# A four-layer state-space kernel: the recurrence step reordered with D*u as a 17th state, and the tail computed from tokens with x loaded in pieces

**Profile.** The page is one execution under the profiler, slowest core; times in us unless marked ns, Lnnn a source line. Parts: engine busy times, 40 slices in busy tenths (PEclk is TensorE's granted clock), DMA queues, the critical chain, the costliest instruction groups (busy, mean ns, idle before and its releaser), DMA issues. The chain is left out here.

```text
span 754.0 us, 9403 instructions; the slowest of 8 cores (748.9 to 754.0 us)
## 1 busy us (share of the span) xinstructions
PE 590.1 (78%) x3224; PEld 413.1 (55%) x3224; DVE 591.4 (78%) x1071; ACT 320.4 (42%) x1044; POOL 150.1 (20%) x90
## 2 busy tenths in 40 slices
PE   6997009999598999959899999697999959762330
PEld 5775008979232799753249978232898843231100
DVE  2889993689998647999954789995658999948990
ACT  4766111168762204877420268771104877210000
POOL 0000000204444002244400214442011344400000
PEclk9999559997799999689999978899999689975555
DMA  8999933865398598256966835496587345879999
GB/s 269 333 338 325 343 127 125 270 193 168 99 279 267 197 271 271 67 189 212 292 212 200 270 129 197 135 294 229 186 272 232 99 153 179 282 222 331 367 350 316
DMA packets 35103, 175.14 MB, mean 232 GB/s; under 512 B 3248, under 2 KB 3376, under 8 KB 35056
## 3 DMA queue, kind: packets, MB, share of 16 engines
q1 hardware_dynamic: 30832, 155.67, 63.6%
q10 hardware_dynamic: 4224, 18.87, 7.0%
HBM read 155.66 MB, written 18.87 MB: 231 GB/s over the span
## 5 line engine op out<-in xcount | busy, mean ns | idle before, releaser
L745 PE MATMUL acc<-big,ys 128*72 128x512 f32 x384 | 182.1, 635 | 47.3 <-DVE zs L1207 31.9
L952 ACT ACTIVATE dA<-delta,neg_a 128x64 f32<-128x64 f32 x720 | 177.0, 334 | 30.5 <-DVE delta L1221 17.7
L1012 POOL TENSOR_TENSOR weighed<-st,c_wide 128x1152 f32<-128x1152 f32 x48 | 127.7, 2659 | 229.1 <-DVE st L1270 144.9
L745 PEld LDWEIGHTS acc<-big,ys 128*72 128x72 f32 x384 | 57.2, 152 | 169.5 <-issue 111.5
L1270 DVE TENSOR_TENSOR_SCAN st<-dA,drive 128x1152 f32<-128x1152 f32 x48 | 122.5, 2552 | 0.3
L693 PEld LDWEIGHTS mm<-pn,big 128*128 128x128 f32 x768 | 86.2, 192 | 4.8 <-issue 4.8
L693 PE MATMUL mm<-pn,big 128*128 128x128 f32 x768 | 86.7, 275 | 1.9 <-DVE pn L1094 1.9
L732 PE MATMUL acc<-hid,big 128*128 128x128 f32 x576 | 82.5, 309 | 0.0
L732 PEld LDWEIGHTS acc<-hid,big 128*128 128x128 f32 x576 | 78.8, 222 | 2.3 <-issue 1.8
L348 PE MATMUL sums<-big,con 128*128 128x288 f32 x256 | 64.8, 418 | 5.9 <-DMA con<-con_dram 5.9
L1246 DVE TENSOR_TENSOR drive<-mm,sig 128x1152 f32<-128x1152 f32 x48 | 64.0, 1334 | 0.6 <-PE mm L770 0.2
(11 more groups left out here) (174 smaller groups left out, 736.4 us busy)
## 6 DMA issues: line engine op xcount, KB each, us to landing
big<-outw_dram SPq DMA_DIRECT2D x64, 768.0 KB, 5.1
big<-inp_dram SPq DMA_DIRECT2D x48, 768.0 KB, 5.5
big<-pe_dram SPq DMA_DIRECT2D x32, 768.0 KB, 6.4
big<-x_dram SPq DMA_DIRECT2D x32, 576.0 KB, 20.2
big<-x_dram SPq DMA_DIRECT2D x5, 2304.0 KB, 9.5
out_dram<-big ACTq DMA_DIRECT2D x5, 2304.0 KB, 10.4
xa_more<-x_dram SPq DMA_DIRECT2D x3, 2304.0 KB, 20.9
out_dram<-xa_more ACTq DMA_DIRECT2D x3, 2304.0 KB, 15.7
```

The source lines that it names most:

```text
L745: ins = pe.matmul(acc[0:TOK, c, :], ys[:, m, :], w, start=(m == 0), stop=(m == KI - 1))
L952: ins = act.activation(dA[:, n % 2, s, :].rearrange("p (b t) -> p b t", t=T)[:, :, 1:T], d, func, bias=bias, scale=neg_a[:, l, a:a + 1])
L1012: pool.tensor_tensor(weighed[:, m % 2].rearrange("p t n -> p n t"), st[:], c_wide[:], ALU.mult).then_inc(weighted, 1)
```

**Old kernel.**

| | before |
|---|---|
| time, median of 3 runs | 757.92 us |
| the profiled execution | 755.76 us |
| its span on the slowest core | 754.0 us |
| busy on that core: TensorE | 590.1 us (78%) |
| VectorE | 591.4 us (78%) |
| ScalarE | 320.4 us (42%) |
| GpSimd | 150.1 us (20%) |
| moved by DMA | 155.66 MB read, 18.87 MB written |
| granted TensorE clock, mean | 0.858 |

**Computes.**

```python
def layer(x):                                  # x + conv_ref(group_norm(x))
    tok = pool_3x3(group_norm(x)) @ pe_w + pe_b        # 9 tokens an image, 768 wide
    h = layer_norm(tok) * ln_g + ln_b
    xs, z = split(h @ in_w)                            # 1536 each
    u = silu(conv1d(xs, conv_w) + conv_b)
    d_r, Bp, Cp = split(u @ xproj_w)                   # 48, 16, 16
    delta = softplus(d_r @ dtproj_w + dtproj_b)
    for t in range(9):                                 # 1536 channels x 16 states
        s = exp(delta[t] * A) * s + delta[t] * Bp[t] * u[t]   # layer 3: 1 + delta[t] * A
        y[t] = (s * Cp[t]).sum(states)
    y = (y + u * D) * silu(z)
    out = y @ out_w                                    # 2048 channels at 3 x 3 points
    return x + bilinear_resize(out, 24, 12)
```

**Modification.**

- D*u is written by ScalarE into a 17th place behind the 16 products of state and C; the sum over them goes to a free stretch of PSUM, and the gate reads it there. The separate multiply-add of D is gone.
- VectorE's order in a step was scan, drive of the next step, sum, product with D, gate. It is scan, sum, gate, drive of the next step. The second group of step sizes is made ahead of the first drive, and the last of the 12 products of state and C is made by VectorE and not GpSimd.
- The third group of z goes to the spare bank, so the output product starts once the first two groups are gated.
- The modes' sum `sm` is replaced by `tsum`, the layers' outputs summed as they come, 72 tokens by 2048 channels. The last layer's output isn't turned: it is added to `tsum`, split into three bf16 parts in that form (the first quarter of the channels by VectorE, the others by GpSimd and ScalarE), and multiplied by the resize matrix, masked to one image at a time, so that 72 rows are contracted.
- A piece is one image by 512 channels (576 KB). Each is loaded by itself into whatever place is free (the ring, or tiles no longer needed), most of them in the last recurrence; each is stored by itself.

```diff
-    weighed = sb("weighed", [P, 2, TOK, STATE], F32)
+    weighed = sb("weighed", [P, 2, TOK, STATE + 1], F32)
     sq = st
-    diag = weighed[R_BC:DBC, 1].rearrange("p t n -> p (t n)")
+    diag = weighed[R_BC:DBC, 1].rearrange("p t n -> p (t n)")[:, 0:STATE * TOK]
...
+    psum = ps("psum", [P, CHUNKS + NB + 1, 512], F32)
+    acc, mm, misc = psum[:, 0:CHUNKS], psum[:, CHUNKS:CHUNKS + NB], psum[:, CHUNKS + NB]
+    halves = (psum[:, CHUNKS:2 * CHUNKS], psum[:, 0:CHUNKS])
+    b_wide = mm.rearrange("p k n -> p (k n)")[:, 0:STATE * TOK].rearrange("p (n t) -> p n t", t=TOK)
+    side = (acc[:, CHUNKS - 1], misc)
...
+    tail = STATE * TOK - (NB - 1) * 512
+    def total(m):
+        at = tail + m % 5 * TOK
+        return mm[:, NB - 1, at:at + TOK]
+    def products_of(m):
+        return weighed[:, m % 2, :, 0:STATE].rearrange("p t n -> p n t")
...
-            for n in range(SLOTS):
-                for k in range(SLOT_UNITS):
-                    sp.wait_ge(*unit_used(LAYERS * UNITS - RING + n * SLOT_UNITS + k))
-                at = (FIRST_SLOT + LAST_SLOT + n) % SLOTS
-                sp.dma_start(slot(big, at).rearrange("p (b n) -> p b n", b=QB), x_unit(x, n)).then_inc(x_full[n], 16)
+            def pieces(n, some):
+                for i in some:
+                    sp.dma_start(place_of(n, i), x_unit(x, n)[:, i, :]).then_inc(x_full[n], 16)
+            def ring_pieces(n, some):
+                for i in some:
+                    last = -(-(i + 1) * PIECE // (WT * P)) - 1
+                    sp.wait_ge(*unit_used(LAYERS * UNITS - RING + min(n, SLOTS - 1) * SLOT_UNITS + last))
+                    pieces(n, (i,))
+            sp.wait_ge(z_done, LAYERS * IN_UNITS // 2)
+            pieces(late_unit, (0,))
+            sp.wait_ge(u_ready, LAYERS * len(CONV))
+            for g in range(len(HG)):
+                sp.wait_ge(h_ready[g], LAYERS)
+            pieces(early_unit, range(QB))
+            side_made(sp, LAYERS - 1, "dt", groups - 1)
+            sp.wait_ge(pn_ready, LAYERS * CHUNKS)
+            sp.wait_ge(r_sq, LAYERS * CHUNKS)
+            pieces(spare_unit, range(QB))
+            for n in range(SLOTS - 2):
+                ring_pieces(n, range(QB))
+            sp.wait_ge(driven, LAYERS * KI)
+            sp.wait_ge(dA_ready, LAYERS * KI)
+            pieces(late_unit, (1,))
+            sp.wait_ge(scanned, LAYERS * KI - 1)
+            pieces(late_unit, (2,))
+            ring_pieces(SLOTS - 2, (0, 1))
+            sp.wait_ge(scanned, LAYERS * KI)
+            pieces(late_unit, (3,))
+            ring_pieces(SLOTS - 2, (2, 3))
+            ring_pieces(QG * CHUNKS - 1, range(QB))
+            for k in range(CHUNKS * B):
+                n, i = k // QB, k % QB
+                sp.wait_ge(added, k + 1)
+                sp.dma_start(x_unit(out, n)[:, i, :], place_of(n, i)).then_inc(stored, 16)
+            sp.wait_ge(stored, 16 * CHUNKS * B)
...
-                pe.wait_ge(z_ready, (l + 1) * (KI // ZG))
+                pe.wait_ge(z_ready, l * (KI // ZG) + last_z)
...
+                if l == LAYERS - 1:
+                    break
...
+            pe.wait_ge(masked, 1)
+            for c in range(CHUNKS):
+                for i in range(B):
+                    use = c * B + i
+                    if use >= 2:
+                        pe.wait_ge(added, use - 1)
+                    elif use == 1:
+                        pe.wait_ge(out_copied, LAYERS * CHUNKS - 1)
+                    for n, j in product(range(PARTS), range(JC)):
+                        if i == 0 and j == 0:
+                            if c == 0:
+                                pe.wait_ge(split, n + 1)
+                            else:
+                                pe.wait_ge(part_ready, n * (CHUNKS - 1) + c)
+                        ins = pe.matmul(halves[use % 2][:, j, 0:PIX], parts(c, n)[:, j * P:(j + 1) * P], spots[:, i, :],
+                                        start=(n == 0), stop=(n == PARTS - 1))
+                    ins.then_inc(resized, 1)
...
+            def spots_made():
+                act.wait_ge(spread_full, 16)
+                act.wait_ge(gated, LAYERS * KI)
+                for b in range(B):
+                    ins = act.activation(spots[:, b, :], spread[0:TOK, :], ACT.Identity, scale=con[0:TOK, C_MASK + b:C_MASK + b + 1])
+                ins.then_inc(masked, 1)
+            def skip(l, m):
+                n = l * KI + m
+                if n >= 2:
+                    act.wait_ge(summed, n - 1)
+                act.activation(weighed[:, m % 2, :, STATE], us[:, m, 0:TOK], ACT.Identity, scale=v(l, V_D + m)).then_inc(skipped, 1)
...
+                    if m:
+                        skip(l, m - 1)
...
+                skip(l, KI - 1)
+                if l == LAYERS - 1:
+                    spots_made()
+                for c in range(1 if l == LAYERS - 1 else 0, CHUNKS):
                     act.wait_ge(out_summed, l * CHUNKS + c + 1)
-                    act.activation(by_token[:, c * JC * P:(c + 1) * JC * P], acc[0:TOK, c, :], ACT.Copy).then_inc(out_copied, 1)
+                    act.activation(token_chunk(c), acc[0:TOK, c, :], ACT.Copy).then_inc(out_copied, 1)
+            for n in range(PARTS):
+                for c in range(1, CHUNKS):
+                    act.wait_ge(rest_ready, n * (CHUNKS - 1) + c)
+                    act.activation(parts(c, n), token_chunk(c), ACT.Copy).then_inc(part_ready, 1)
...
-                for m in range(KI):
+                for m in range(KI - 1):
                     n = l * KI + m
                     pool.wait_ge(scanned, n + 1)
                     if n >= 2:
                         pool.wait_ge(summed, n - 1)
-                    pool.tensor_tensor(weighed[:, m % 2].rearrange("p t n -> p n t"), st[:], c_wide[:], ALU.mult).then_inc(weighted, 1)
+                    pool.tensor_tensor(products_of(m), st[:], c_wide[:], ALU.mult).then_inc(weighted, 1)
+            pool.wait_ge(split, PARTS)
+            for n in range(PARTS):
+                for c in range(1, CHUNKS):
+                    t = token_chunk(c)
+                    if n == 0:
+                        pool.wait_ge(out_copied, (LAYERS - 1) * CHUNKS + c)
+                        pool.tensor_tensor(t, t, tsum[:, c * JC * P:(c + 1) * JC * P], ALU.add).then_inc(rest_ready, 1)
+                    else:
+                        pool.wait_ge(part_ready, (n - 1) * (CHUNKS - 1) + c)
+                        pool.tensor_tensor(t, t, parts(c, n - 1), ALU.subtract).then_inc(rest_ready, 1)
...
-                    for c in range(CHUNKS):
-                        add_output(l - 1, sm, c)
+                    if l == 1:
+                        o.done(dve.tensor_copy(tsum[:], by_token))
+                    else:
+                        o.done(dve.tensor_tensor(tsum[:], tsum[:], by_token, ALU.add))
...
             def state_sum(l, m):
                 dve.wait_ge(weighted, l * KI + m + 1)
-                dve.tensor_reduce(ys[:, m, :], weighed[:, m % 2], AX.X, ALU.add).then_inc(summed, 1)
-            def skip(l, m):
+                dve.wait_ge(skipped, l * KI + m + 1)
+                dve.tensor_reduce(total(m), weighed[:, m % 2], AX.X, ALU.add).then_inc(summed, 1)
+            def gate(l, m):
+                dve.wait_ge(z_ready, l * (KI // ZG) + m // ZG + 1)
                 dve.wait_ge(summed, l * KI + m + 1)
-                y = ys[:, m, :]
-                return o.done(dve.scalar_tensor_tensor(y, us[:, m, 0:TOK], vec[:, l, V_D + m:V_D + m + 1], y, ALU.mult, ALU.add))
-            def gate(l, m, skipped):
-                dve.wait_ge(z_ready, l * (KI // ZG) + m // ZG + 1)
-                o.wait(skipped)
-                dve.tensor_tensor(ys[:, m, :], ys[:, m, :], zs[:, m, :], ALU.mult).then_inc(gated, 1)
+                dve.tensor_tensor(ys[:, m, :], total(m), zs[:, m, :], ALU.mult).then_inc(gated, 1)
+            def last_product(l):
+                n = l * KI + KI - 1
+                dve.wait_ge(scanned, n + 1)
+                dve.tensor_tensor(products_of(n), st[:], c_wide[:], ALU.mult).then_inc(weighted, 1)
             def scan(l, m):
                 n = l * KI + m
@@ -1286,17 +1431,20 @@
                 step_size(l, 0)
                 exponents(l)
                 weigh_steps(l, 0)
+                step_size(l, 1)
                 dve.wait_ge(b_done, NB * (l + 1))
                 inputs(l, 0)
                 for m in range(KI):
                     scan(l, m)
-                    if m < KI - 1:
-                        inputs(l, m + 1)
                     if m == 0:
-                        step_size(l, 1)
+                        inputs(l, 1)
                         weigh_steps(l, 1)
-                    if m:
+                    else:
                         state_sum(l, m - 1)
+                        if m > Z_TAKEN[0]:
+                            gate(l, m - 1)
+                        if m < KI - 1:
+                            inputs(l, m + 1)
```

(178 more changed lines are left out.)

23 lines of the change are left out of this document (6 added, 17 removed).

**Predicted.** The prediction took VectorE to bound the recurrence and the DMA to bound everything from the first store on. Last gate 15 us earlier, path to first store 21 us, stores 4.5 us: 40.5 us, hence 717 us, range 706 to 742.

**After the run.** Change in run time: -4.1%.

The changed kernel takes 726.96 us (median of 4 runs, 725.55 to 727.68), the kernel before 758.38 us beside it. The ratio is 0.9589, 95% interval 0.9566 to 0.9611: 31 us less.

What follows compares the result with a forecast made beforehand.

Steps and rivals of the forecast that it cites:

- The recurrence step: In the recurrence, each of 44 steps, 5.64 us on VectorE, was to get some 0.2 us shorter, 9 us in all.
- The step size moved forward: In the recurrence, one stalled step size goes; with TensorE's earlier backlog, 1.5 us a layer, 6 us in four.
- The end of a layer: An earlier gate before the last product starts TensorE's backlog sooner; with the stalled step size, 1.5 us a layer.
- From the last gate to the first store: In the tail, this path was to take about 10 us in place of 30.7, removing 21 us.
- From the first store to the end: In the tail, DMA-limited: 54 us of stores plus about 4, 58 in place of 62.6, a gain of 4 to 5 us.
- The rival that did not come: TensorE in the tail: twelve 288-column matmuls an add, 101 us at half clock, total about 760 us; no separate chance given.

**Why the prediction was right, and where its sum was wrong.**

The forecast was 717 us, in a range of 706 to 742, for a kernel that takes 758 us. The measured time is 726.96 us: the direction and the range hold, and the gain is 31 us instead of 41. The range was wide, though, and the gain was added up along the path from the last gate through the first store, which in the changed kernel is not what ends last; that the number came near owes something to luck.

**The main cause of the 31 us.** The transfers of x and of the output, 37.7 MB a core, start earlier and then run nearly without a gap. At the median of the eight cores the first piece of x is issued at 605.4 us instead of 630.2, 24.7 us earlier, its first nine pieces into tiles that need no ring place; and from there to the end it takes 116.4 us instead of 121.9, 5.5 us less. In the windows from 606.6 to 722 us of a span of 724.9 us the DMA engines moved 300, 343, 355 and 336 GB/s; those of the kernel before moved 113, 242 and 193 GB/s from 606.6 to 672 us. Two parts of the change bring this about, about one half each. With the old recurrence put back the cores took 738.1 us instead of 722.8, and the stretch from the first piece of x to the end stayed at 116.8 us; with the new recurrence alone, and the old tail and loads, they took 739.4 instead of 751.5. Moving only those nine pieces behind the other loads took 11.0 us back, most of what tail and loads bring. The shorter path from the last gate to the first store is needed too, but not all of it: with the stores held back by seven adds, some 11 us, the cores took 723.3 us against 722.8, and 118.0 us from the first piece of x on against 116.4.

**The recurrence step.** It was said that a step becomes 0.2 us shorter, in 44 steps 9 us. An ordinary step became 0.12 to 0.13 us shorter: without the product with D it saves 0.40 us, but from the sum to the gate it takes 1.51 us where it took 1.37 to the product with D, and the drive takes 1.38 us up to the scan where it took 1.25. From the first scan of a layer to its last, though, 66.2 to 66.9 us became 64.2 to 64.7, about 8 us in four layers, since most steps that make other step sizes gained more, the first of them 0.2 to 0.8 us. The term was nearly right in its total and not in its make.

**The step size moved forward.** It was said that one stalled step size goes. Before, the multiply-add of the second group of step sizes took 2.77 us in the first step; it now takes 0.30 us. The wait moved to the product behind it. The first line is of the kernel before, the others are of the changed kernel:

```profile
589.99 2.77 DVE L1221 SCALAR_TENSOR_TENSOR delta<-delta,sig 128x144 f32<-128x144 f32 x1
...
575.13 0.30 DVE L1381 TENSOR_TENSOR steps<-steps,us 128x144 f32<-128x144 f32 x1
575.35 0.30 DVE L1366 SCALAR_TENSOR_TENSOR steps<-steps 128x144 f32<-128x144 f32 x1
...
580.29 2.64 POOL L1144 TENSOR_TENSOR weighed<-st,c_wide 128x1152 f32<-128x1152 f32 x1 [20.75 <-ACT c_wide L1043]
580.80 2.29 DVE L1381 TENSOR_TENSOR steps<-steps,us 128x144 f32<-128x144 f32 x1
```

GpSimd's product runs from 580.29 to 582.93 us, and this one, of 144 elements, ends at 583.09. The Trainium skill (SBUF — State Buffer, Who interferes with whom) says that a VectorE instruction with two inputs in SBUF contends with a GpSimd instruction that reads SBUF. The trace agrees, with 2.29 us beside 0.30 us for the same product of another group while GpSimd is idle.

**The end of a layer.** It was said that 1.5 us a layer are won there. From one layer's last scan to the next one's first, the three stretches together took 218.5 us at the median of the cores and now take 213.8, 1.6 us each. TensorE has less left to do: in the last layer the first sum of output products stands 1.2 us after the last gate, where it took 4.4. The last product on VectorE worked against that, with 2.17 us, so that the last gate comes 8.1 us after the last scan's start, and before 7.6. In all the last gate came 11.3 us earlier between the two slowest cores and 11.6 us at the median of all eight (660.8 to 649.2 us), where 15 was said.

**From the last gate to the first store.** Ten microseconds were forecast in place of 30.7, and it was 6.9. The term was 3 us better than forecast; but with the stores held back by some 11 us the cores lost only 0.5 to 1.6 us, so about 10 of these 23.8 us bought nearly nothing.

**From the first store to the end: the step that failed.** The forecast took 54 us for the stores and 4 for late pieces of x and the last landing, and let the DMA engines become the limit only with the first store. They had been nearly full for 50 us by then. When the last gate ended 25.6 MB were still to move, of which 6.7 MB x, and these alone are 19 us at 350 GB/s. The stretch took 68.6 us on the slowest core, more than the 62.6 of before and 10.5 more than the 58 forecast; the last gate (3.7 us short) and the path to the first store (2.8 us over) nearly cancel, so this is where the sum was off. With the last eleven pieces of x left out the cores took 713.3 us, 9.5 less; then the path through the first store holds, 56.6 us from it to the end. The sum should have added all that the queue held from the first free place on and taken the larger of that and the path.

**The rival that did not come.** TensorE in the tail, twelve matmuls of 288 columns to an add, was named as the strongest way to no gain, with 101 us at half clock. From 656.3 to 704.7 us the granted clock was 1.00 and the engine busy for 46.6 of 48.4 us; twelve matmuls took 1.57 us, 50 us for all. The last add ended 20 us ahead of the end.

The rate did not change. With the DMA engines busy for 0.99 to 1.02 of their time they moved 350 GB/s before (stores alone, 19 us), 355 after (loads and stores, 48 us), and 354 and 352 in the tails of the kernels with the stores held back by seven adds and with nine pieces of x loaded late (39 and 70 us). The Trainium skill (HBM Reference, Specifications (TRN2)) puts a core's share of its memory, while its neighbour streams too, at about 358 GB/s; the traces agree, with 350 to 355 in these windows. So from the first piece of x on there is little left but to move fewer bytes or start sooner.

**What to carry to other kernels.**

When a tail is bound by the DMA engines, the first store is not where their work begins: sum every byte that is queued from the first moment a place is free, and compare it with the path of the compute. Free places for the last loads can be found outside the ring, in tiles whose last use is over; here nine such pieces were worth 11 us. A shorter compute path pays only until it goes below the queue: here the last 11 us of it bought 0.5 to 1.6 us.

**What the runs showed that was not expected.**

- VectorE's product of state and C takes 2.17 us for 1152 elements with both inputs in SBUF and a result written 17 elements apart, with GpSimd idle, where its product with one input in PSUM and a dense result takes 1.35 us. Which difference costs the 0.8 us was not tried.
- The resize by 72-row matmuls, a masked matrix and twelve matmuls to an add, ran at a granted clock of 1.00 from 656.3 to 704.7 us, with TensorE busy for 46.6 of 48.4 us, where the old form, with four matmuls and then a wait (busy for 6.4 of 19.0 us), stood at 0.50. The engine did three times the matmuls and never set the end.
- The two parts of the change gave 12.1 and 13.9 us alone and 29.2 together. The recurrence alone starts x 17.1 us earlier, but the old tail then ends with the last gate, 10.7 us earlier, and the stretch from the first piece of x to the end grows from 121.9 to 126.4 us. In the new tail that stretch stays, at 116.8 us with the old recurrence and 116.4 with the new one, so there an earlier start of x counts nearly in full. This is read from the profiles; no run took it apart further.
